# A graph and expert kernel: the pair stage begins with pairs known to be complete, the pair table is built by matmuls, and the raw weights lie in place

## What was changed

All weights are loaded early, straight into the places of their low parts, and the split rewrites them there; one piece a group is split beside stage one, three in each of the last two groups, two after it. Matmuls of 8x112 marks build the pair table. A third row of the table says which pairs are not complete after the first 12 groups; for the first eight pairs SyncE waits only for the sends of those 12 groups where a pair is complete. ScalarE and VectorE wait for the sends of the groups whose buffers stage two overwrites (all but the last) before their first steady step. W1 is raw: ScalarE applies gamma and beta to the turned rows (xf), VectorE makes the high part from xf, and the sum with b2 goes straight into ysb. The input of group 1 and its statistics move ahead, into the edge stage.

```diff
-PIECES = E * KD
-EARLY = 8
-W2B = 2
-BESIDE = GROUPS - 2
-LATE = [(2, n) for n in range(BESIDE, PIECES)] + [(1, n) for n in range(EARLY, PIECES)]
-LB = 5
+PIECES = [(w, e, k) for w in (1, 2) for e in range(E) for k in range(KD)]
+FIRST_LOADS = 4
+POOL_LOWS = 12
+BESIDE = [1] * (GROUPS - 2) + [3, 3, 2]
+KNOWN = GROUPS - 2
...
+        raw_ctx = ExitStack()
+        w1raw = raw_ctx.enter_context(nc.sbuf_tensor("w1raw", [P, E, 2, KD, H], F32))
+        raw_ctx.enter_context(nc.sbuf_tensor("w2gap", [P, E, KH, D], F32))
+        w2raw = raw_ctx.enter_context(nc.sbuf_tensor("w2raw", [P, E, KH, D], F32))
+        raw_ctx.close()
...
+        zg = [a.rearrange("p (s d) -> p s d", s=G) for a in (arena_z[:, G * ROW:2 * G * ROW], zg_last[:, :], arena_z[:, 0:G * ROW])]
...
+        xf = sb("xf", [P, KD * PAIR], F32)
...
+            def load_w(n):
+                w, e, _ = PIECES[KD * n]
+                if w == 1:
+                    sp.dma_start(w1raw[:, e:e + 1, 1, :, :].rearrange("p a k h -> p (a k) h"),
+                                 W1[e:e + 1, :, :].rearrange("a (k p) h -> p (a k) h", p=P)).then_inc(w_in[n], 16)
                 else:
+                    sp.dma_start(w2raw[:, e:e + 1, :, :].rearrange("p a k d -> p (a k) d"),
+                                 W2[e:e + 1, :, :].rearrange("a (k p) d -> p (a k) d", p=P)).then_inc(w_in[n], 16)
...
-            for n in range(EARLY):
-                sp.dma_start(stage[n], piece1(n)).then_inc(stage_in[n], 16)
+            for n in range(FIRST_LOADS):
+                load_w(n)
             sp.wait_ge(block_turned, EBLK)
-            for h in range(2):
-                load_x(0, 0, h)
+            for b in range(2):
+                for h in range(2):
+                    load_x(b, b, h)
+            for n in range(FIRST_LOADS, len(PIECES) // KD):
+                load_w(n)
             sp.wait_ge(table_ready, 1)
...
-            sp.wait_ge(filled, 16 * (E + 3))
-            for b in range(RZ):
-                sp.wait_ge(sent[b], 16 * 2 * G * len(range(b, GROUPS, RZ)))
-            sp.wait_ge(late_low, len(LATE))
-            sp.wait_ge(late_read, PIECES - EARLY)
+            sp.wait_ge(tails_ready, 1)
+            _, ends_at = nc.values_load_multi_w_load_instructions(
+                tail_i[0:1, 0:E], engines=(sp.engine,), min_val=0, max_val=E * CAP,
+                skip_runtime_bounds_check_because="an expert's rows end within its slots")
+            for r in ends_at:
+                sp.dma_start(slots[bass.ds(r, PAIR), :].rearrange("(n p) d -> p n d", p=P), filler[:, :, :]).then_inc(filled, 16)
+            for h in range(2):
+                sp.wait_ge(x1_out[h], 16 * (GROUPS + h))
+            sp.wait_ge(tables_ready, 1)
+            sp.wait_ge(turns_ready, 1)
...
+            def rows_sent(i, u):
+                if isinstance(i, int) and i < 2:
+                    late = sp.value_load(tile_i[0:1, 2, UN * i + u:UN * i + u + 1], min_val=0, max_val=1)
+                else:
+                    late = 1
+                for b in range(RZ):
+                    known = len(range(b, KNOWN, RZ))
+                    sp.wait_ge(sent[b], 32 * G * known + 32 * G * (len(range(b, GROUPS, RZ)) - known) * late)
+                sp.wait_ge(filled, 16 * 3 + 16 * E * late)
             for u in range(ZB):
-                load_z(pair_row(0, u), u)
+                r = pair_row(0, u)
+                rows_sent(0, u)
+                load_z(r, u)
+            sp.wait_ge(filled, 16 * (E + 3))
...
             def next_z(i, u):
                 r = pair_row(i, u)
+                if isinstance(i, int) and i < 2:
+                    rows_sent(i, u)
                 sp.wait_ge(zx_mm, UN * i + u - ZB + 1)
                 sp.wait_ge(meta_ready, UN * i + u - ZB + 1)
                 load_z(r, u)
...
+            for u in range(UN):
+                next_z(1, u)
+            rows_sent(2, 0)
+            with sp.Fori(2, NPAIR // UN) as i:
...
-            def low1(n):
-                e, k = n // KD, n % KD
-                wait_apart(pool, w1_high, n + 1, pool_passed)
-                pool.tensor_tensor(w1l[:, e, k, :], stage[n], w1h[:, e, k, :].bitcast(F32), ALU.subtract).then_inc(w1_low, 1)
+            def low(n):
+                w, e, k = PIECES[n]
+                wait_apart(pool, w_high, n + 1, pool_passed)
+                pool.tensor_tensor(w1l[:, e, k, :], w1raw[:, e, 1, k, :], w1h[:, e, k, :].bitcast(F32), ALU.subtract).then_inc(low_pool, 1)
...
+                    if g == 2:
+                        pe.wait_ge(chosen_ready, 1)
+                        ranks(0)
                     turn_x(g, 2)
                     turn_x(g, 3)
-                if older:
+                if older and g > 2:
+                    pe.wait_ge(chosen_ready, g - 1)
+                    if g - 2 == KNOWN:
+                        nc.tensor.matmul(bank[7][0:E, 64:65], chosen[:, :, 0], onesb[:, 0:1], start=True, stop=True)
                     ranks(g - 2)
...
+            pe.wait_ge(chosen_ready, GROUPS)
+            nc.tensor.matmul(bank[6][:, 0:E], onesb[:, :], earlier[:, :, G], start=True, stop=True)
+            nc.tensor.matmul(bank[6][0:E, E:E + 1], earlier[:, :, G], onesb[:, 0:1], start=True, stop=True).then_inc(count_mm, 1)
             ranks(GROUPS - 1)
-            late_bias(0, 2 * LB - 1)
-            pe.wait_ge(routed, GROUPS)
-            nc.tensor.matmul(bank[6][:, 0:E], onesb[:, :], earlier[:, :, G], start=True, stop=True).then_inc(count_mm, 1)
+            pe.wait_ge(tiles_ready, 1)
+            nc.tensor.matmul(bank[4][0:E, 0:1], before[0:E, 0:E], tiles_b[:, :], start=True, stop=True).then_inc(starts_mm, 1)
+            pe.wait_ge(marks_ready, 1)
+            nc.tensor.matmul(bank[5][:, 0:3 * TABLE], ones[0:E, :], marks[:, :, :].rearrange("p w n -> p (w n)"), start=True, stop=True).then_inc(table_mm, 1)
...
+            scales_1 = x_scales(1, 1)
+            first_round = edge_before + pick_round(0, edge_before, x_scales(0, 0, first=True), scales_1)
...
+            def lows(g):
+                first = POOL_LOWS + sum(BESIDE[:g])
+                for n in range(first, first + BESIDE[g]):
+                    low(n)
...
+            t.did(v.tensor_scalar(known_c[:, :], bank[7][0:E, 64:65], 0.0, None, ALU.add))
+            lows(GROUPS)
             for _ in route(GROUPS - 1, (GROUPS - 1) % RZ, full=False):
                 pass
-            for _ in place(GROUPS - 1, (GROUPS - 1) % RZ):
+            places = place(GROUPS - 1, (GROUPS - 1) % RZ)
+            t.then(v.tensor_scalar(pair_rows[:, :], iota_d[0:1, 0:TABLE], float(PAIR), None, ALU.mult))
+            t.then(v.tensor_scalar(full_ci[:, :], known_c[:, :], 8, None, ALU.arith_shift_right))
+            t.did(v.tensor_copy(full_c[:, :], full_ci[:, :]))
+            dve.wait_ge(count_mm, 1)
+            t.then(v.tensor_scalar(cnt_c[:, :], bank[6][0:E, E:E + 1], float(PAIR - 1), None, ALU.add))
+            t.then(v.tensor_scalar(tiles_ci[:, :], cnt_c[:, :], 8, None, ALU.arith_shift_right))
+            v.tensor_copy(tiles_b[:, :], tiles_ci[:, :]).then_inc(tiles_ready, 1)
+            v.tensor_tensor(tail_i[:, :], bank[6][0:1, 0:E], base_e[0:1, :], ALU.add).then_inc(tails_ready, 1)
+            t.then(v.tensor_copy(tiles_c[:, :], tiles_ci[:, :]))
+            t.did(v.tensor_scalar(jump_c[:, :], tiles_c[:, :], float(-PAIR), float(CAP), ALU.mult, ALU.add))
+            dve.wait_ge(starts_mm, 1)
+            t.did(v.tensor_tensor(ends_c[:, :], bank[4][0:E, 0:1], tiles_c[:, :], ALU.add))
+            t.then(v.tensor_tensor(stop_c[:, :], bank[4][0:E, 0:1], full_c[:, :], ALU.add))
+            v.tensor_scalar(marks[:, 0, :], iota_d[0:E, 0:TABLE], ends_c[:, :], None, ALU.is_ge)
+            v.tensor_scalar(marks[:, 1, :], iota_d[0:E, 0:TABLE], ends_c[:, :], jump_c[:, :], ALU.is_ge, ALU.mult)
+            v.tensor_scalar(marks[:, 2, :], iota_d[0:E, 0:TABLE], stop_c[:, :], None, ALU.is_ge).then_inc(marks_ready, 1)
+            for _ in range(3):
+                next(places, None)
+            dve.wait_ge(table_mm, 1)
+            summed = bank[5][:, 0:3 * TABLE].rearrange("p (w n) -> p w n", w=3)
+            t.did(v.tensor_copy(tile_e[:, :], summed[:, 0, :]))
+            t.then(v.tensor_tensor(tile_row[:, :], summed[0:1, 1, :], pair_rows[:, :], ALU.add))
+            v.tensor_scalar(tile_i[:, 0, :], tile_e[0:1, :], float(E - 1), None, ALU.min)
+            v.tensor_copy(tile_i[:, 1, :], tile_row[:, :])
+            v.tensor_tensor(tile_i[:, 2, :], summed[0:1, 2, :], tile_e[0:1, :], ALU.subtract).then_inc(tables_ready, 1)
+            for _ in places:
...
-            for e in range(E):
-                t.did(v.scalar_tensor_tensor(out=tile_e[:, :], in0=iota_d[:, 0:TABLE], scalar=ends[:, e:e + 1], in1=tile_e[:, :], op0=ALU.is_ge, op1=ALU.add))
-                t.then(v.tensor_scalar(tmp_t[:, :], iota_d[:, 0:TABLE], ends[:, e:e + 1], jump[:, e:e + 1], ALU.is_ge, ALU.mult))
```

(235 more changed lines are left out.)

190 lines of the change are left out of this document (41 added, 149 removed).

## The program it belongs to

```python
x = x + _L0_gnn_ref(_layernorm(x), edge_weight, src, dst)      # X @ W, W 256x256 scattered from the edges with src, dst < 256
# then, on layernorm(x), with 12500 rows of 256, 8 experts, 2 per row:
xn = (x - mu) * rsqrt(var + EPS) * gamma + beta
logits = einsum('bsd,de->bse', xn, Wr) + br
top_vals, top_idx = top_k(logits, 2);  w = softmax(top_vals)
for e in range(8):
    h = gelu(einsum('bsd,dh->bsh', xn, W1[e]) + b1[e])         # 256 -> 512
    y_e = einsum('bsh,hd->bsd', h, W2[e]) + b2[e]              # 512 -> 256
    y = y + y_e * w_full[..., e, None]
x = x + y
```

## Baseline

| what | value |
| --- | --- |
| time, median of 3 runs | 1030.05 us (1028.12 to 1030.51) |
| the profiled execution: its own time, its span | 1025.03 us, 1023.3 us |
| mean granted TensorE clock | 0.92 |
| busy in the span: PE, DVE, ACT, POOL | 902.0, 736.5, 635.5, 607.2 us |
| PE busy, 310 to 360 us | 14.25 of 50 us, clock 0.50 |
| PE busy, 380 to 1000 us | 620 of 620 us, clock 1.00 |

### Its profile

The page is one execution under the profiler, slowest core; times in us unless marked ns, Lnnn a source line. Parts: engine busy times, 40 slices in busy tenths (PEclk is TensorE's granted clock), DMA queues, the critical chain, the costliest instruction groups (busy, mean ns, idle before and its releaser), DMA issues. The chain is left out here.

```text
span 1023.3 us, 25466 instructions
## 1 busy us (share of the span) xinstructions
PE 902.0 (88%) x6852; PEld 864.4 (84%) x6853; DVE 736.5 (72%) x2301; ACT 635.5 (62%) x1325; POOL 607.2 (59%) x465
## 2 busy tenths in 40 slices
PE   4658898989874289999999999999999999999993
PEld 3447777777764289999999999999999999999993
DVE  6858999999956356777777777777777777777771
ACT  2726666666642157666677666677667676666772
POOL 4130777777777614585656665656665564755664
PEclk9788989898975589999999999999999999999997
DMA  6085867686655544464544554545555454555543
GB/s 185 1 230 127 252 203 251 203 254 205 214 170 187 183 115 74 78 103 87 94 83 83 84 90 85 93 83 83 85 92 90 79 88 83 89 88 90 85 73 42
DMA packets 101336, 124.89 MB, mean 122 GB/s; under 512 B 17048, under 2 KB 78912, under 8 KB 101164
## 3 DMA queue, kind: packets, MB, share of 16 engines
q0 software_dynamic: 39904, 53.56, 30.1%
q1 hardware_dynamic: 61080, 69.98, 23.9%
q10 hardware_dynamic: 308, 0.85, 0.3%
HBM read 51.93 MB, written 72.42 MB: 122 GB/s over the span
## 5 line engine op out<-in xcount | busy, mean ns | idle before, releaser
L595 POOL DMA_INDIRECT out_dram<-ysb,yid x210 | 386.5, 1841 | 272.9 <-ACT ysb L1469 130.9
L790 PE MATMUL psum<-xh,w1s 128*128 128x256 f32 x1680 | 311.1, 285 | 0.0
L790 PEld LDWEIGHTS psum<-xh,w1s 128*128 128x128 f32 x1680 | 257.1, 189 | 0.0
L579 POOL DMA_INDIRECT slots<-arena_z,pos x196 | 195.3, 997 | 93.8 <-issue 58.2
L803 PE MATMUL psum<-w2h,hl 128*128 x840 | 237.6, 283 | 0.0
L803 PE MATMUL psum<-w2l,hh 128*128 x840 | 237.2, 282 | 0.0
L803 PE MATMUL psum<-w2h,hh 128*128 x840 | 236.2, 281 | 0.0
L790 PE MATMUL psum<-xl,w1s 128*128 128x256 f32 x840 | 235.2, 280 | 0.0
L1255 DVE TENSOR_TENSOR hl<-hact,hh 128x512 fp32r<-128x512 f32 x210 | 145.6, 693 | 87.0 <-ACT hh L1313 86.6
L1313 ACT ACTIVATE xh<-psum 128x512 fp32r<-128x512 f32 x105 | 62.8, 598 | 197.7 <-PE psum L777 197.6
L1452 ACT ACTIVATE hact<-psum,b1T 128x256 f32<-128x256 f32 x420 | 174.5, 467 | 14.1 <-PE psum L790 2.7
(11 more groups left out here) (192 smaller groups left out, 1080.8 us busy)
## 6 DMA issues: line engine op xcount, KB each, us to landing
zin<-slots SPq DMA_DIRECT2D x105, 260.0 KB
arena_x<-in_x_dram SPq DMA_DIRECT2D x14, 512.0 KB, 5.4
out_dram<-arena_s SPq DMA_DIRECT2D x14, 512.0 KB
arena_x<-in_x_dram SPq DMA_DIRECT2D x13, 384.0 KB, 4.8
out_dram<-arena_s SPq DMA_DIRECT2D x13, 384.0 KB
stage_all<-in_L_ffn_W_dram SPq DMA_DIRECT2D x19, 256.0 KB, 3.0
out_dram<-ysb,yid POOLq DMA_INDIRECT x210, 4.3
slots<-arena_z,pos POOLq DMA_INDIRECT x196
```

The costliest lines, as they stand in the source:

```text
L579: pool.indirect_dma_start(slots[:, :], bass.IndirectOffsetOnAxis(ap=pos[b][0:n, k, s:s + 1], axis=0), zg[b][0:n, s, :], None).then_inc(sen ...
L595: pool.indirect_dma_start(out[:, :], bass.IndirectOffsetOnAxis(ap=yid[u % MB][:, n:n + 1], axis=0), ysb[u % YB][:, n, :], None, compute_op ...
L790: last = nc.tensor.matmul(bank[2 + 2 * b + q][:, m * PAIR:(m + 1) * PAIR], w1s[b][:, w, k, hb * P:(hb + 1) * P], xs[b][:, k * PAIR:(k + 1) ...
```

## A guess before measuring

GpSimd's unbroken sends, with the first pair loaded only after the last, were taken to bound the turn of the stages. The sum was 1030 - 35 - 4 + 5, about 996 us, range 984 to 1011 us.

## On the chip

Faster: a run takes 2.6% less time than it did.

The changed kernel takes 1001.97 us (median of 4 runs, 999.93 to 1002.93), the kernel before 1029.2 us (4 runs): a ratio of 0.9737, 95% interval 0.9722 to 0.9753, or 27.2 us less. The profiled execution took 1001.43 us with a span of 999.7 us; against the profiled execution of before that is 23.6 us. The profiled execution of before lies 4 us under the median of its runs, so the two traces account for 23.6 us; the rest is not in them.

The account below looks back on a forecast made before the run.

Parts of the forecast that it names:

- The early start is the whole gain: Turn of the stages: first pairs need only 12 groups, so they need not wait for the last send; 35 us gained.
- The pace of the pairs holds: Steady state: 6.1 us a pair on TensorE; ScalarE gains 336 ns, VectorE about 310 ns, both staying near 5 us.
- The 0.4 us a pair that were to lead to 1038 us: Rival: longer chain through ScalarE, VectorE and scatter queue adds 0.4 us to 105 pairs, 42 us; chance of slower 0.05.
- The sends some 4 us sooner: Before the turn of the stages: earlier work for group 1 may start GpSimd's sends some 4 us sooner.
- The pipeline halts for group 12 and goes on at about 340 us: Turn of the stages: halt before pair 2 until group 12 is sent at 336 us, resuming about 340, formerly after 374.9.
- Five microseconds for the scatters: First eight pairs: no scatter until the last send, output buffers fill, each pair waits for the one before; costs 5 us.

## Looking back

### Why the prediction came out nearly right, with three steps off

The forecast was 996 us with a range of 984 to 1011 us, for a measured 1001.97 us; it took 34 us off and 27.2 us came. The direction and the main cause held. Three steps were off: when the sends start, what the pipeline then waits for, and what the scatters cost.

**The early start is the whole gain: right.** The first pairs were said to need only 12 of the 14 groups, where the kernel before waits for the last send. With only that wait put back, and the early weights and the short table kept, the kernel took 1028.23 us, a ratio to the kernel before of 0.9995 (0.9983 to 1.0007). This is the main cause of the measured outcome: TensorE turns the first pair at 333.21 us, 27.2 us sooner than in the kernel before:

```profile
360.38 1.11 PE L777 MATMUL psum<-ident,zin 128*128 128x128 f32 x4 [18.53 <-DMA zin<-slots]
```

The run also bears out that the late weight pieces and the nine-microsecond table of the kernel before were hidden: taking them away shortens nothing as long as GpSimd's sends, 196 at about 1.28 us start to start, end the stage.

**The pace of the pairs holds: right.** ScalarE was said to gain 336 ns of work a pair and VectorE about 310 ns, both with room. Between 500 and 900 us, some 65 pairs, ScalarE is busy 297.08 instead of 276.58 us and VectorE 308.55 instead of 287.05 us, which is 0.31 and 0.33 us a pair; TensorE runs 3400 matmuls in the 400 us in both kernels. The 0.4 us a pair that were to lead to 1038 us did not come.

**The sends some 4 us sooner: this step failed.** They were to start at about 96 us, since group 1's input and statistics were done ahead; they started at 103.2 us, 2.9 us later than before. The change put 12 dependent VectorE steps of 7 values a partition right beside 12 GpSimd splits (the subtractions that make the low parts of weights), and each step waited for a whole split: 1.11 to 1.21 us instead of 0.17 us, so the first sum of stage one came at 71.2 us. The prediction set no term for this meeting. With the splits taken off GpSimd (ScalarE copied those pieces instead, and their low parts were left out), the steps took 0.17 us, the first sum came 12.4 us sooner, the sends started at 96.2 us and the kernel took 995.13 us. With the splits only put off until those steps were done, they met the next such chain and the sends started at 101.8 us (1000.9 us, not clear of the changed kernel). So the 4 us were there, and the collision took them and 2.9 us more: 7.0 us of sends, 6.8 us of time. The page "SBUF — State Buffer" of the Trainium skill says, in the section "Who interferes with whom", that the port pair shared by VectorE and GpSimd is an exclusive lock, and that a VectorE instruction with two SBUF inputs contends for it with a GpSimd instruction that reads SBUF, as does one in a 2-port mode. The trace agrees: 1.19 us for a step beside a split, 0.17 us without. In the kernel before, eight splits ran in the same place and slowed nothing; VectorE then did sums that read PSUM (0.69 us) and statistics with one input (0.34 us each).

**The pipeline halts for group 12 and goes on at about 340 us: this step failed.** TensorE was to stand before the third pair until the sends of group 12, the thirteenth of 14, were done, and to go on at 340 us, or at 336 us with the 4 us. In the changed kernel no engine waits last for those sends: before the third pair's turn, at 343.34 us, TensorE waits 1.28 us, and for that pair's load. The third pair's first matmul came at 349.87 us, against 374.94 us before, 14 us later than forecast. Some 7.7 us of that go with the late start of the sends: with the splits taken off GpSimd the same matmul came at 342.20 us. The other 6 us had no term. The table was to be ready by 318 us and was ready at 323.48 us, and SyncE issues eight writes of blanks (320.8 to 327.2 us) ahead of the first load, so that load is issued at 330.1 us and not near 318 us; the third pair's load then comes behind the first two pairs' first steps (it is issued at 340.24 us, just after VectorE has read the first pair's four values, at 339.86 us). How the 6 us divide was not measured. With the first two loads issued ahead of the blanks, the first turn came 3.9 us sooner, but the third pair's load fell behind the blanks, its turn came 5.0 us later, and the kernel took 1010.92 us. How much a better order of that queue would give back was not measured.

**Five microseconds for the scatters: too much.** GpSimd does scatter nothing until 360.0 us, and the first pairs wait for one another, but between 350 and 980 us TensorE lost only 1.0 us (79.0 us busy between 420 and 500 us, else without a gap).

That the forecast total came within 6 us of the measured one is in part luck, because these errors offset one another: 14 us too much in the point where the pipeline goes on, about 4 us too much against it, and 3.6 us by which the two traces lie closer together than the medians, which stays open.

### What to carry to other kernels

Ask first which queue ends a stage: where one engine's sends end it, work hidden beside them is worth nothing, and starting the next stage on data that is known to be complete is worth the wait it takes away (27 us here). When work is moved beside another engine's, price the meeting and not only the length: here a chain of tiny dependent VectorE steps beside GpSimd tensor operations cost one GpSimd operation, 1.2 us, per step. Where loads, stores and constants share one queue, follow each load to the next and not only the first: here two loads moved ahead delayed the third, and the kernel lost 9 us.

### What the runs showed of the hardware

The slow steps take the time of a split and not their own: 7 values a partition cost 1.19 us beside a split and 0.17 us without, so 12 of them cost some 12 us. The trace suggests that it works the other way round too: in the changed kernel the send that starts at 336.69 us, beside VectorE's 1.22 us cast of a pair's W1 at 336.51 us, takes 1.89 us where the median is 0.97 us.

```profile
336.51 1.22 DVE L1241 CAST w1s<-w 128x2048 fp32r x1
336.69 1.89 POOL L571 DMA_INDIRECT slots<-arena_z,pos  x1 [0.30 <-issue]
```

All five sends of that kernel that overlap such a cast take 1.51 to 1.98 us. The same section of "SBUF — State Buffer" in the Trainium skill counts casts among the instructions that can enter a 2-port mode and so contend; these rows fit it, but no run separated the two.
